# Two linear layers of a network: norms on ScalarE, sums on GpSimd, and two rows in flight

## The chip, the cores and the metric

The kernel runs on one core of one Trainium2 chip, in one launch. The metric is the device time of that launch in microseconds (us): the median of several runs, lower is better.

## What is computed

The network has eight sub-layers that all act on one residual array `x` of 8 x 512 x 256 float32 numbers (batch, sequence, width). Each has the form `x = x + layernorm(f(layernorm(x)))`. This case is about the two whose `f` is a linear layer, the sixth (called A here) and the eighth and last (B):

```python
def _layernorm(x, axis=-1, eps=1e-05):
    m = jnp.mean(x, axis=axis, keepdims=True)
    v = jnp.var(x, axis=axis, keepdims=True)
    return (x - m) / jnp.sqrt(v + eps)

def _L2_ffn_ref(x, CB, SCB, bias):            # layer A
    out = jnp.einsum('bsk,nk->bsn', x, CB)
    return out * (SCB * (1.0 / 127.0)) + bias

def _L3_ffn_ref(x, w_freq_real, w_freq_imag, bias):     # layer B
    w = jax.lax.complex(w_freq_real, w_freq_imag)
    x_freq = jnp.fft.fft(x, axis=-1)
    y_freq = jnp.einsum('bnd,do->bno', x_freq, w)
    return jnp.real(jnp.fft.ifft(y_freq, axis=-1)) + bias
```

## The kernel before, in words

The residual stays in SBUF for the whole launch as `core.X`, 128 partitions x 32 tiles x 256 (`NT` = 32; a row of the batch is `TPB` = 4 tiles of 128 positions). The layers run one after the other, each in a block of its own: all engines meet at its end, and its semaphores are cleared by SP (`Signals.clear`) before the next begins. A block holds one instruction stream per engine, and streams wait for one another by semaphores only.

`linear_layer` (line 3341) is called for A (names `l2f_...` in the profile) and for B (`l3f_...`, with `dft` set and with the output to store). It goes through the batch row by row. For a row `b`:

- VectorE, `front` (stages in `norm_stage` and `front_stage`, lines 125 to 150): `bn_stats` on each of the four tiles of X, `bn_aggr` on each, then the reciprocal root of the variance as a chain of some dozen tiny operations on 128x4 numbers (lines 131 and 99 to 108), each of which waits for the one before, and then four `tensor_scalar` that write the normalised row `xn` (line 150).
- TensorE: eight 128x128 transposes of `xn` into PSUM `pt` (line 187), and then, once ScalarE has copied them to SBUF as `xT` (line 3429), eight matmuls of 256 columns in float32 into PSUM `py` (line 3418). The profile shows a float32 matmul as two instructions, so these are 16.
- VectorE again: A multiplies by the column scale and 1/127 (line 3454); both add the bias, broadcast over the partitions (line 3458), which leaves `y` in SBUF; then `back`: statistics, roots, four `tensor_scalar` into `core.tmp` (line 166) and one 128x1024 sum into X (line 175).

There is one `xn`, one `xT`, one `pt` and one `py`. The order is fixed by the streams: VectorE does the front of row b+1 as soon as row b is turned, and then bias and back of row b; TensorE waits for the front, turns, waits for ScalarE's copy and for VectorE to have read `py`, and multiplies. VectorE's, ScalarE's and TensorE's rows stand in hardware loops (`Fori`). GpSimd has no work in these layers.

Ahead of the rows, B folds the Fourier transforms into the weights: VectorE negates a table (line 3440), TensorE multiplies (line 3394, 32 instructions; line 3404, 16), and VectorE takes the result out of PSUM twice (lines 3442 and 3444). A has nothing to prepare. B stores row b of X by a DMA on SP's queue once row b+1's `py` has been read (line 3379), and its last row in a block of its own at the end.

The MoE layers, elsewhere in the kernel, compute statistics and roots of eight tiles in one chain (lines 1242 to 1250), followed by one more tiny product, -mean times root; ScalarE then normalises with an Identity whose scale and bias are operands of one number per partition (lines 1150 and 2261). The convolution of another layer uses the same instruction on 512 columns that lie in PSUM (line 1740).

Of the kernel before, what the change touches and what calls it, by code (L numbers as in the profile page):

```python
# [7 lines left out]
F32 = mybir.dt.float32  # L8
# [3 lines left out]
ALU = mybir.AluOpType  # L12
# [3328 lines left out]
def linear_layer(core, name, w_dram, scale_dram, bias_dram, dft=None, out_dram=None):  # L3341


    nc = core.nc
    with ExitStack() as ctx:
        sb = lambda n, shape, dt=F32: ctx.enter_context(nc.sbuf_tensor(f"{name}_{n}", shape, dt))
        sem = Signals(nc, ctx, name)
        xn = sb("xn", [P, TPB, DIM])
        xT = sb("xT", [P, KC, SEQ])
        w = sb("w", [P, KC, DIM])  # L3350
        bias = sb("bias", [P, DIM])
        scale = sb("scale", [P, DIM])
        y = sb("y", [P, TPB, DIM])
# [4 lines left out]
        pt = ctx.enter_context(nc.psum_tensor(f"{name}_pt", [P, KC, SEQ], F32))  # L3358
        py = ctx.enter_context(nc.psum_tensor(f"{name}_py", [P, TPB, DIM], F32))
        loaded, w_ready, w_acc = sem("loaded"), sem("w_ready"), sem("w_acc")  # L3360
        xn_ready, turned, xT_ready, y_ready, y_read = (sem(n) for n in ("xn_ready", "turned", "xT_ready", "y_ready", "y_read"))
        chain_dve = sem("chain_dve")
        stored = sem("stored")
        loads = 16 * (5 if dft else 3)
# [3 lines left out]
        def _(sp):  # L3368
            sp.dma_start(bias[:, :], row_of(bias_dram).broadcast_to([P, DIM])).then_inc(loaded, 16)
# [4 lines left out]
            else:  # L3374
                sp.dma_start(w[:, :, :], w_dram.rearrange("(k p) n -> p k n", p=P)).then_inc(loaded, 16)
                sp.dma_start(scale[:, :], row_of(scale_dram).broadcast_to([P, DIM])).then_inc(loaded, 16)
            if out_dram is not None:
                for b in range(BATCH - 1):
                    sp.wait_ge(y_read, b + 2)
                    store_row(sp, core, out_dram, b, stored)  # L3380
                sp.wait_ge(stored, 16 * (BATCH - 1))

        @block.tensor
        def _(pe):
            pe.wait_ge(loaded, loads)
            if dft:

                pe.wait_ge(w_ready, 1)
                for part, terms in enumerate([((0, 0), (1, 1)), ((1, 0), (0, 2))]):
                    for m in range(KC):  # L3390
                        n = 0
                        for wi, ci in terms:
                            for k in range(KC):
                                last = pe.matmul(pt[:, part, m * DIM:(m + 1) * DIM], wf[:, wi, k, m * P:(m + 1) * P],  # L3394
# [5 lines left out]
                for m in range(KC):  # L3400
                    n = 0
                    for part, ci in ((0, 0), (1, 2)):
                        for k in range(KC):
                            last = pe.matmul(py[:, m, :], fw[:, part, k, m * P:(m + 1) * P], cs[:, ci, k, :],  # L3404
# [3 lines left out]
                pe.wait_ge(w_ready, 3)  # L3408

            def row(b):  # L3410
                pe.wait_ge(xn_ready, b + 1)
                transposes(pe, core, xn, pt, turned)
                pe.wait_ge(xT_ready, b + 1)
                if not (isinstance(b, int) and b == 0):
                    pe.wait_ge(y_read, b)
                for j in range(TPB):
                    for k in range(KC):
                        last = pe.matmul(py[:, j, :], xT[:, k, j * P:(j + 1) * P], w[:, k, :], start=k == 0, stop=k == KC - 1)  # L3418
                last.then_inc(y_ready, 1)

            row(0)
            with pe.Fori(1, BATCH) as b:
                row(b)

        @block.scalar
        def _(act):
            def copy_xT(b):
                act.wait_ge(turned, b + 1)
                act.activation(xT[:, :, :], pt[:, :, :], ACT.Copy).then_inc(xT_ready, 1)
            copy_xT(0)  # L3430
            with act.Fori(1, BATCH) as b:
                act.wait_ge(y_ready, b)
                copy_xT(b)

        @block.vector
        def _(dve):
            chain = Chain(dve, chain_dve)
            if dft:
                dve.wait_ge(loaded, loads)
                dve.tensor_scalar(cs[:, 2, :, :], cs[:, 1, :, :], -1.0, None, ALU.mult).then_inc(w_ready, 1)  # L3440
                dve.wait_ge(w_acc, 1)
                dve.tensor_copy(fw[:, :, :, :], pt[:, :, :].rearrange("p a (m n) -> p a m n", m=KC)).then_inc(w_ready, 1)
                dve.wait_ge(w_acc, 2)
                dve.tensor_scalar(w[:, :, :], py[:, 0:KC, :], 1.0 / DIM, None, ALU.mult).then_inc(w_ready, 1)
            front(dve, chain, core, 0, xn, xn_ready)
            chain.restart()

            def row(b, last):
                if not last:
# [110 lines left out]
```

## Time and profile before

| | us |
|---|---|
| median of 3 runs | 6376.76 |
| lowest and highest run | 6374.53, 6377.94 |
| the profiled execution, its own time | 6378.35 |
| its span, from the first to the last instruction | 6376.5 |
| mean granted TensorE clock (1 is full) | 0.837 |

In the profile, PE is TensorE, PEld its weight load, DVE VectorE, ACT ScalarE, POOL GpSimd and SP SyncE, which issues most DMAs. L3418 is line 3418 of the kernel. Times in a timeline count from the start of the span; a row of it may stand for several instructions of one kind (x4), and its second column then runs from the first one's start to the last one's end. Brackets at a row's end tell how long the engine had been idle and what released it. The granted clock is 0.50 at the lower of TensorE's two levels (1.2 GHz) and 1.00 at the upper (2.4 GHz).

### The profile page before, as it was taken

The page shows a single profiled execution, that of the slowest core. Times are in us where ns is not written, and L with a number is a line of the kernel's source. Part 1 is how long each engine was busy: PE and PEld are TensorE (multiplying, and loading weights), DVE is VectorE, ACT ScalarE, POOL GpSimd, SP SyncE. Part 2 cuts the span into 40 slices and gives each one's busy share as a digit, 9 for nine tenths or more (in the row PEclk, how much of TensorE's full clock was granted, in tenths as well). Part 3 has the DMA queues.
Part 4 walks back from the last instruction along what each step waited for, and adds up shares of the span by engine and source line. Part 5 has one row for each costly group of instructions (what it writes and reads, how often), then busy time and mean ns, then how long its engine had stood idle before and what let it go on. Part 6 is the DMA issues. An engine that isn't in the chain of part 4 may idle for free. (4 is left out here: it accounts for less than half of the span.)

```text
span 6376.5 us, 68071 instructions
## 1 busy us (share of the span) xinstructions
PE 4369.1 (69%) x19525; PEld 2303.3 (36%) x19724; DVE 4616.7 (72%) x10426; ACT 2877.2 (45%) x5656; POOL 2875.3 (45%) x2084
## 2 busy tenths in 40 slices
PE   4400100898857998898899884598488887488884
PEld 2200000555533333333333332365234333244443
DVE  6699998554267999999999997412666665555557
ACT  3222222113436666666666652343244443277770
POOL 1289898002336887887888883122311110000000
PEclk7655555898878999999999998699688888699997
DMA  0200000002523444444444444132322220244431
GB/s 32 79 0 0 1 0 0 15 0 62 162 81 116 142 146 137 144 149 146 142 147 150 143 149 145 63 94 78 96 72 64 72 64 17 45 74 71 67 48 34
DMA packets 288202, 517.40 MB, mean 81 GB/s; under 512 B 36815, under 2 KB 197262, under 8 KB 287598
## 3 DMA queue, kind: packets, MB, share of 16 engines
q1 hardware_dynamic: 262510, 467.06, 25.3%
q0 software_dynamic: 12288, 33.57, 1.6%
q10 hardware_dynamic: 13056, 12.59, 0.6%
q8 instruction: 163, 2.67, 0.2%
q14 instruction: 185, 1.52, 0.1%
HBM read 428.82 MB, written 84.28 MB: 80 GB/s over the span
## 5 line engine op out<-in xcount | busy, mean ns | idle before, releaser
L1873 POOL TENSOR_TENSOR scans_G<-scans_G,scans_Cs 128x1024 f32<-128x1024 f32 x512 | 1226.1, 2399 | 357.1 <-DVE scans_G L1949 353.8
L1949 DVE TENSOR_TENSOR_SCAN scans_G<-scans_dA,scans_B 128x1024 f32<-128x1024 f32 x512 | 1169.4, 2284 | 58.9 <-ACT scans_dA L1723 7.0
L1571 PE MATMUL scans_py<-scans_G,ident 128*128 128x512 f32 x2048 | 988.2, 606 | 8.4 <-POOL scans_G L1873 5.6
L1723 ACT ACTIVATE scans_dA<-scans_delta,scans_A 128x511 f32<-128x511 f32 x1024 | 669.1, 717 | 250.3 <-DVE scans_G L1949 248.8
L1941 DVE TENSOR_TENSOR scans_B<-scans_B,scans_du 128x1024 f32<-128x1024 f32 x512 | 617.9, 1207 | 3.0 <-PE scans_B L1559 1.6
L1571 PEld LDWEIGHTS scans_py<-scans_G,ident 128*128 128x128 f32 x2048 | 391.9, 193 | 370.8 <-issue 284.0
L1559 PE MATMUL scans_B<-scans_parts,scans_pick 128*128 128x512 bf16 x940 | 292.2, 386 | 224.2 <-DVE scans_G L1949 218.1
L3283 DVE CUSTOM_DVE_ANT_0 causal_prob<-causal_far,causal_pscore 128x384 f32<-128x384 f32 (+3 forms) x512 | 243.5, 485 | 277.3 <-PE causal_pscore L3046 268.3
L480 PE MATMUL scan_pk<-ident,qkv 64*128 64x64 f32 x384 | 51.9, 317 | 542.9 <-ACT scan_kqv L508 509.9
L525 ACT ACTIVATE scan_seen<-scan_states 128x1024 f32<-128x1024 f32 x128 | 131.1, 1024 | 617.4 <-DVE scan_states L637 470.8
L2808 ACT ACTIVATE lsh_prob<-lsh_pscore,lsh_top 128x512 f32<-128x512 f32 x256 | 175.9, 687 | 459.7 <-DVE lsh_top L2887 458.9
L3183 ACT ACTIVATE causal_prob<-causal_prob,causal_top 128x384 f32<-128x384 f32 (+3 forms) x512 | 286.6, 560 | 159.2 <-DVE causal_top L3283 156.7
L2886 DVE TENSOR_REDUCE lsh_top<-lsh_pscore 128x1 f32<-128x512 f32 x256 | 176.0, 688 | 248.2 <-PE lsh_pscore L2728 247.8
L580 POOL TENSOR_TENSOR tmp<-scan_seen,scan_kqv 128x1024 f32<-128x1024 f32 x128 | 300.5, 2348 | 49.4 <-ACT scan_seen L525 43.0
L2622 POOL TENSOR_TENSOR lsh_tied<-lsh_same,lsh_later 128x512 bf16<-128x512 bf16 x64 | 79.0, 1234 | 539.1 <-DVE lsh_same L2872 538.6
L584 POOL TENSOR_TENSOR tmp<-tmp 128x512 f32<-128x512 f32 (+2 forms) x384 | 303.8, 791 | 30.1
L3053 PE MATMUL causal_pturn<-ident,causal_prob 128*128 128x128 f32 x1280 | 237.6, 285 | 65.7 <-ACT causal_probT L3191 61.8
L1559 PEld LDWEIGHTS scans_B<-scans_parts,scans_pick 128*128 128x128 bf16 x1024 | 80.5, 98 | 546.4 <-DVE scans_G L1949 391.1
L3032 POOL CAST causal_parts<-causal_rest 128x512 bf16<-128x512 f32 x32 | 19.6, 611 | 509.3 <-DVE causal_rest L3274 509.3
L480 PEld LDWEIGHTS scan_pk<-ident,qkv 64*128 64x128 f32 x384 | 44.1, 216 | 551.2 <-ACT scan_kqv L508 516.4
L626 DVE TENSOR_TENSOR scan_prod<-scan_states,scan_kqv 128x256 f32<-128x256 f32 x512 | 190.0, 411 | 57.3 <-ACT scan_prod L519 57.1
L3191 ACT ACTIVATE causal_probT<-causal_pturn 128x384 f32<-128x384 f32 (+3 forms) x512 | 216.5, 423 | 0.7 <-PE causal_pturn L3053 0.7
(470 smaller groups left out, 10323.8 us busy)
## 6 DMA issues: line engine op xcount, KB each, us to landing
scans_Cs<-c_rows SPq DMA_DIRECT2D x512, 512.0 KB, 3.7
lsh_stack<-lsh_query_parts SPq DMA_DIRECT2D x256, 128.0 KB, 3.0
causal_stack<-qk_parts SPq DMA_DIRECT2D x256, 128.0 KB, 6.9
lsh_others<-lsh_angles SPq DMA_DIRECT2D x64, 256.0 KB, 4.2
sorted_x<-scan_blank SPq DMA_DIRECT2D x2, 6144.0 KB
moe_xs<-sorted_x SPq DMA_DIRECT2D x48, 256.0 KB, 3.3
moe_sorted_y<-moe_ys ACTq DMA_DIRECT2D x48, 256.0 KB, 3.7
qk_parts<-causal_parts SPq DMA_DIRECT2D x24, 512.0 KB, 4.2
```

The source lines that it names most:

```text
L580: chain.link(pool.tensor_tensor(times_q[:, :, :, :], seen[:, n % 2 * G:(n % 2 + 1) * G, :, :], kqv[:, h % 2, tokens, 1, :].unsqueeze(2).br ...
L584: chain.link(pool.tensor_tensor(times_q[:, :, :, 0:width], times_q[:, :, :, 0:width], times_q[:, :, :, width:2 * width], ALU.add))
L1559: last = pe.matmul(B[:, s % 2, i, :], pick[:, Q * (s % NQ) + i, :], parts[:, p, :], start=True, stop=True)
L1571: done = pe.matmul(py[:, c % 2, :], core.ident[:, :], G[:, s % REUSE, i, :], start=False, stop=q == NQ - 1 and i == Q - 1)
L1723: done = act.activation(dA[:, s % RING, i, 1:], delta[:, p, c, 1:], ACT.Exp, scale=A[:, side(b), c, Q * q + i:Q * q + i + 1])
L1873: pool.tensor_tensor(G[:, s % REUSE, :, :], G[:, s % REUSE, :, :], Cs[:, s % RING, :, :], ALU.mult).then_inc(hc_ready, 1)
L1941: dve.tensor_tensor(B[:, s % 2, :, :], B[:, s % 2, :, :], du[:, p, c, :].unsqueeze(1).broadcast_to([P, Q, SEQ]), ALU.mult).then_inc(g_read ...
L1949: dve.tensor_tensor_scan(flat(G[:, s % REUSE, :, :]), flat(dA[:, s % RING, :, :]), flat(B[:, s % 2, :, :]), 0.0, ALU.mult, ALU.add).then_i ...
L3053: last = pe.transpose(pturn[:, n % 2, j, :], prob[:, n % 4, j * P:(j + 1) * P], core.ident[:, :])
L3183: act.activation(part, part, ACT.Exp, bias=top[:, n % 4:n % 4 + 1], scale=-1.0, accum_out=total[:, 0, i, h:h + 1]).then_inc(s.exp_ready, 1)
L3191: act.activation(probT[:, (BLOCKS * b + block) % RING, r, 0:i + 1, :], pturn[:, n % 2, 0:i + 1, :], ACT.Copy).then_inc(s.copied, 1)
L3283: dve.tensor_tensor_reduce(out=prob[:, n % 4, 0:width], in0=far[:, h, SEQ - width:], in1=pscore[:, n % 2, 0:width], scale=1.0, scalar=LARG ...
```

## The change

It rewrites `linear_layer` and nothing else.

- ScalarE does both norms' scaling, with Identity, scale = root and bias = -mean x root: `normalise` writes `xn` from X, `finish` writes `tmp` straight from PSUM.
- VectorE keeps statistics and roots. One step (`row_stats_of`) serves the back norm of row b and the front norm of row b+3 together: eight tiles, one chain of roots on 128x8 numbers, and one product for -mean x root. Steps 0 and 1 ahead of the loop serve row 0 and rows 1 and 2.
- The bias is a matmul with one contraction row, ones (1x128) times bias (1x256), added to each of the four products. A's column scale and 1/127 go into the weights, once.
- GpSimd adds `tmp` to X; SP's stores wait for that sum.
- `pt`, `py`, `xT`, `tmp`, the statistics and the roots have two buffers, `xn` three. All loops are written out. TensorE turns row b+1 ahead of the product of row b, ScalarE normalises row b+3, finishes row b, and copies row b+2.
- The bias is loaded last, as 1x256; three semaphores are new.
- In B the statistics of rows 0 to 2 come ahead of the fold, and row 0 is turned ahead of it.

```diff
@@ linear_layer @@
+    AHEAD = 3
-        xn = sb("xn", [P, TPB, DIM])
-        xT = sb("xT", [P, KC, SEQ])
+        xn = sb("xn", [P, AHEAD, TPB, DIM])
+        xT = sb("xT", [P, 2, KC, SEQ])
-        bias = sb("bias", [P, DIM])
+        bias, ones = sb("bias", [1, DIM]), sb("ones", [1, P])
-        y = sb("y", [P, TPB, DIM])
+        tmp = sb("tmp", [P, 2, TPB, DIM])
+        stats, mv, rs = sb("stats", [P, 2, 2 * TPB, 6]), sb("mv", [P, 2, 2 * TPB, 2]), sb("rs", [P, 2, 4, 2 * TPB])
...
                 for b in range(BATCH - 1):
-                    sp.wait_ge(y_read, b + 2)
+                    sp.wait_ge(added, b + 1)
                     store_row(sp, core, out_dram, b, stored)
...
+        @block.gpsimd
+        def _(pool):
+            pool.memset(ones[:, :], 1.0).then_inc(consts, 1)
+            for b in range(BATCH):
+                pool.wait_ge(y_read, b + 1)
+                xb = core.X[:, TPB * b:TPB * (b + 1), :]
+                pool.tensor_tensor(xb, xb, tmp[:, b % 2, :, :], ALU.add).then_inc(added, 1)
...
         def _(pe):
-            pe.wait_ge(loaded, loads)
+            def turn(b):
+                pe.wait_ge(xn_ready, b + 1)
+                wait_from(pe, xT_ready, b - 1)
+                if b == 1 and dft:
+                    pe.wait_ge(w_ready, 2)
+                transposes(pe, core, xn[:, b % AHEAD, :, :], pt[:, b % 2, :, :], turned)
+
+            def product(b):
+                pe.wait_ge(xT_ready, b + 1)
+                wait_from(pe, y_read, b - 1)
+                if b == 0:
+                    pe.wait_ge(w_ready, W_STEPS)
+                for j in range(TPB):
+                    for k in range(KC):
+                        pe.matmul(py[:, b % 2, j, :], xT[:, b % 2, k, j * P:(j + 1) * P], w[:, k, :], start=k == 0, stop=False)
+                    last = pe.matmul(py[:, b % 2, j, :], ones[:, :], bias[:, :], start=False, stop=True)
+                last.then_inc(y_ready, 1)
+
+            turn(0)
+            pe.wait_ge(consts, 1)
+            pe.wait_ge(loaded, LOADS)
...
+            for b in range(BATCH):
+                if b + 1 < BATCH:
+                    turn(b + 1)
+                product(b)
...
         def _(act):
+            def identity(out, src, step, at):
+                return act.activation(out, src, ACT.Identity, bias=rs[:, step % 2, 1, at:at + 1], scale=rs[:, step % 2, 0, at:at + 1])
+
+            def normalise(b, step, at):
+                act.wait_ge(stats_done, step + 1)
+                wait_from(act, turned, b - AHEAD + 1)
+                for j in range(TPB):
+                    last = identity(xn[:, b % AHEAD, j, :], core.X[:, TPB * b + j, :], step, at + j)
+                last.then_inc(xn_ready, 1)
+
             def copy_xT(b):
                 act.wait_ge(turned, b + 1)
-                act.activation(xT[:, :, :], pt[:, :, :], ACT.Copy).then_inc(xT_ready, 1)
+                wait_from(act, y_ready, b - 1)
+                act.activation(xT[:, b % 2, :, :], pt[:, b % 2, :, :], ACT.Copy).then_inc(xT_ready, 1)
+
+            def finish(b, step):
+                act.wait_ge(stats_done, step + 1)
+                wait_from(act, added, b - 1)
+                for j in range(TPB):
+                    last = identity(tmp[:, b % 2, j, :], py[:, b % 2, j, :], step, j)
+                last.then_inc(y_read, 1)
+
+            normalise(0, 0, 0)
             copy_xT(0)
+            normalise(1, 1, 0)
+            normalise(2, 1, TPB)
+            copy_xT(1)
+            for b in range(BATCH):
+                if b + AHEAD < BATCH:
+                    normalise(b + AHEAD, b + 2, TPB)
+                finish(b, b + 2)
+                if b + 2 < BATCH:
+                    copy_xT(b + 2)
...
         def _(dve):
             chain = Chain(dve, chain_dve)
+
+            def row_stats_of(step, tiles):
+                n = len(tiles)
+                for i, tile in enumerate(tiles):
+                    chain.mark(dve.bn_stats(stats[:, step % 2, i, :], tile))
+                chain.wait()
+                for i in range(n):
+                    chain.mark(dve.bn_aggr(mv[:, step % 2, i, :], stats[:, step % 2, i, :]))
+                chain.wait()
+                y, v, half, t = (rs[:, step % 2, i, 0:n] for i in range(4))
+                chain.mark(dve.tensor_scalar(v, mv[:, step % 2, 0:n, 1], LN_EPS, None, ALU.add))
+                rsqrt(dve, chain, y, v, half, t)
+                dve.scalar_tensor_tensor(out=v, in0=mv[:, step % 2, 0:n, 0], scalar=-1.0, in1=y, op0=ALU.mult, op1=ALU.mult).then_inc(stats_done, 1)
+
+            row_stats_of(0, tiles_of(0))
+            row_stats_of(1, tiles_of(1) + tiles_of(2))
+            dve.wait_ge(loaded, LOADS)
...
+            else:
+                dve.scalar_tensor_tensor(out=w[:, :, :], in0=w[:, :, :], scalar=1.0 / 127.0, in1=scale[:, :].unsqueeze(1).broadcast_to([P, KC, DIM]),
+                                         op0=ALU.mult, op1=ALU.mult).then_inc(w_ready, 1)
             chain.restart()
+            for b in range(BATCH):
                 dve.wait_ge(y_ready, b + 1)
+                if b < 2:
+                    dve.wait_ge(xn_ready, b + 1 + b)
+                else:
+                    dve.wait_ge(y_read, b - 1)
+                row_stats_of(b + 2, [py[:, b % 2, j, :] for j in range(TPB)] + (tiles_of(b + AHEAD) if b + AHEAD < BATCH else []))
                 chain.restart()
```

## Rows read from the trace of the kernel before

**Rows 1.** The page, its first line: span of the profiled execution.

```profile
span 6376.5 us, 68071 instructions
```

**Rows 2.** Who waited for whom from 6255 us on: us in total, times, longest.

```profile
PE l3f_pt L187 <- DVE l3f_xn L150: 43.0, 7, 9.0
```

**Rows 3.** Row loop of the last layer: us, busy PE, PEld, DVE, ACT, POOL, clock, DMA, GB/s.

```profile
6268.00:6372.00 104.00, 51.47 (x169) 39.91 (x166) 91.81 (x366) 7.17 (x7) 0.00 (x0) 0.70 0.10 35
```

**Rows 4.** Timeline of the last layer: start us, us, instruction, [idle before <-releaser].

```profile
6267.84 1.04 PE L187 MATMUL l3f_pt<-ident,l3f_xn 128*128 128x128 f32 x8
...
6268.05 1.23 DVE L3458 TENSOR_TENSOR l3f_y<-l3f_py,l3f_bias 128x1024 f32<-128x1024 f32 x1 [0.85 <-PE l3f_py L3418]
...
6268.92 1.02 ACT L3429 ACTIVATE l3f_xT<-l3f_pt 128x1024 f32<-128x1024 f32 x1 [6.50 <-PE l3f_pt L187]
...
6269.30 1.41 DVE L125 BATCH_NORM_STATS2 stats<-l3f_y 128x6 f32<-128x256 f32 x4
...
6269.99 3.72 PE L3418 MATMUL l3f_py<-l3f_w,l3f_xT 128*128 128x256 f32 x16 [1.11 <-ACT l3f_xT L3429]
...
6273.61 1.38 DVE L166 TENSOR_SCALAR tmp<-l3f_y,mv,rs 128x256 f32<-128x256 f32 x4
...
6282.75 1.97 PE L187 MATMUL l3f_pt<-ident,l3f_xn 128*128 128x128 f32 x8 [9.04 <-DVE l3f_xn L150]
...
6285.83 5.80 PE L3418 MATMUL l3f_py<-l3f_w,l3f_xT 128*128 128x256 f32 x16 [1.11 <-ACT l3f_xT L3429]
...
6370.85 1.23 DVE L175 TENSOR_TENSOR X<-X,tmp 128x1024 f32<-128x1024 f32 x1
```

**Rows 5.** Timeline of the first linear layer, its first and last work on VectorE.

```profile
5372.20 1.41 DVE L125 BATCH_NORM_STATS2 stats<-X 128x6 f32<-128x256 f32 x4 [2.58 <-PEq L68]
...
5500.55 1.23 DVE L175 TENSOR_TENSOR X<-X,tmp 128x1024 f32<-128x1024 f32 x1
```

**Rows 6.** Timeline around the start of the last layer.

```profile
6227.54 1.22 DVE L175 TENSOR_TENSOR X<-X,tmp 128x1024 f32<-128x1024 f32 x1
...
6231.43 0.36 SPq L3369 DMA_DIRECT2D l3f_bias<-in_l3f_bias  x1
...
6238.70 0.43 DVE L3440 TENSOR_SCALAR l3f_cs<-l3f_cs 128x512 f32<-128x512 f32 x1 [9.94 <-DMA l3f_cs<-in_l3f_sin]
...
6252.98 0.69 DVE L3444 TENSOR_SCALAR l3f_w<-l3f_py 128x512 f32<-128x512 f32 x1 [3.81 <-PE l3f_py L3404]
```

**Rows 7.** Timeline of the MoE layer: statistics of eight tiles and their use.

```profile
1486.29 2.71 DVE L1242 BATCH_NORM_STATS2 row_stats<-X 128x6 f32<-128x256 f32 x8 [2.82 <-POOL moe_before L1007]
...
1489.71 0.17 DVE L1248 TENSOR_SCALAR row_rs<-row_mv 128x8 f32<-128x8 f32 x1
...
1492.41 4.04 ACT L1150 ACTIVATE moe_xn<-X,row_rs 128x256 f32<-128x256 f32 x8 [20.40 <-DVE row_rs L1250]
```

**Rows 8.** Groups of ScalarE by line and form: count, busy us, mean ns, idle before.

```profile
L1740 ACT ACTIVATE scans_u<-scans_pw,scans_vec,scans_cw 128x512 f32<-128x512 f32 x64 | 49.9, 780 | 111.0 <-POOL scans_u L1827 73.8 <-issue 28.7 <-PE scans_pw L1587 8.4
...
L2251 ACT ACTIVATE moe_ys<-moe_py 128x256 f32<-128x256 f32 x78 | 29.9, 384 | 80.6 <-PE moe_py L2194 80.6
```

**Rows 9.** Groups of GpSimd by line and form.

```profile
L1873 POOL TENSOR_TENSOR scans_G<-scans_G,scans_Cs 128x1024 f32<-128x1024 f32 x512 | 1226.1, 2399 | 357.1 <-DVE scans_G L1949 353.8 <-POOL scans_parts L1843 0.3
```

**Rows 10.** Timeline: VectorE beside GpSimd, in two other layers.

```profile
1191.99 1.97 POOL L709 COPY fin_os<-qkv 128x1024 f32 x1 [34.90 <-PE fin_pt L187]
...
1192.13 1.85 DVE L102 TENSOR_TENSOR rs<-rs 128x4 f32<-128x4 f32 x1
...
1872.70 3.60 POOL L1882 TENSOR_TENSOR scans_pick<-ident_bf 128x2048 bf16<-128x2048 bf16 x1
...
1873.22 0.38 DVE L1383 BATCH_NORM_AGGREGATE row_mv<-row_stats 128x2 f32<-128x6 f32 x4
1873.63 2.69 DVE L1386 TENSOR_SCALAR row_rs<-row_mv 128x4 f32<-128x4 f32 x1
```

**Rows 11.** Timeline of TensorE after a wait, in another layer.

```profile
1198.40 3.78 PE L751 MATMUL fin_py<-fin_wd,fin_mid 128*128 128x256 f32 x8 [3.14 <-DVE fin_mid L849]
```

More of the change, by code:

```diff
@@ L3357, in linear_layer @@
             fw = sb("fw", [P, 2, KC, DIM])
[L3358 to L3361, printed above, removed]
+        pt = ctx.enter_context(nc.psum_tensor(f"{name}_pt", [P, 2, KC, SEQ], F32))
+        py = ctx.enter_context(nc.psum_tensor(f"{name}_py", [P, 2, TPB, DIM], F32))
+        loaded, w_ready, w_acc, consts = sem("loaded"), sem("w_ready"), sem("w_acc"), sem("consts")
+        stats_done, xn_ready, turned, xT_ready, y_ready, y_read, added = (sem(n) for n in "stats_done xn_ready turned xT_ready y_ready y_read added".split())
         chain_dve = sem("chain_dve")
         stored = sem("stored")
-        loads = 16 * (5 if dft else 3)
+        LOADS, W_STEPS = 16 * (5 if dft else 3), 3 if dft else 1
         block = sem.block()
@@ L3393, in _ @@
                             for k in range(KC):
-                                last = pe.matmul(pt[:, part, m * DIM:(m + 1) * DIM], wf[:, wi, k, m * P:(m + 1) * P],
+                                last = pe.matmul(pt[:, 1, part, m * DIM:(m + 1) * DIM], wf[:, wi, k, m * P:(m + 1) * P],
                                                  cs[:, ci, k, :], start=n == 0, stop=n == 2 * KC - 1)
@@ L3403, in _ @@
                         for k in range(KC):
-                            last = pe.matmul(py[:, m, :], fw[:, part, k, m * P:(m + 1) * P], cs[:, ci, k, :],
+                            last = pe.matmul(py[:, 1, m, :], fw[:, part, k, m * P:(m + 1) * P], cs[:, ci, k, :],
                                              start=n == 0, stop=n == 2 * KC - 1)
@@ L3407, in _ @@
                 last.then_inc(w_acc, 1)
[L3408 to L3419, printed above, removed]
@@ L3446, in _ @@
             chain.restart()
-            def row(b, last):
-                if not last:
-                    dve.wait_ge(turned, b + 1)
-                    front(dve, chain, core, b + 1, xn, xn_ready)
+            for b in range(BATCH):
                 dve.wait_ge(y_ready, b + 1)
-                if not dft:
-                    chain.link(dve.scalar_tensor_tensor(out=y[:, :, :], in0=py[:, :, :], scalar=1.0 / 127.0,
-                                                        in1=scale[:, :].unsqueeze(1).broadcast_to([P, TPB, DIM]),
-                                                        op0=ALU.mult, op1=ALU.mult))
-                src = py if dft else y
-                dve.tensor_tensor(y[:, :, :], src[:, :, :], bias[:, :].unsqueeze(1).broadcast_to([P, TPB, DIM]),
-                                  ALU.add).then_inc(y_read, 1)
-                dve.wait_ge(y_read, b + 1)
-                back(dve, chain, core, b, y)
+                if b < 2:
[3 more added lines that the diff above has]
+                row_stats_of(b + 2, [py[:, b % 2, j, :] for j in range(TPB)] + (tiles_of(b + AHEAD) if b + AHEAD < BATCH else []))
@@ L3462, in row @@
                 chain.restart()
-            with dve.Fori(0, BATCH - 1) as b:
-                row(b, False)
-            row(BATCH - 1, True)
 def whole_network(nc, a, out):
```

15 lines of the change are left out of this document (4 added, 11 removed).

## The prediction

> **What bounds the kernel now.** I read the page first, for the span [rows 1], then what the last layer's engines wait for. TensorE's transposes wait 43.0 us for VectorE's normalised rows [rows 2], and in the layer's row loop, from 6268 to 6372 us, VectorE is busy 91.8 of 104 us, TensorE 51.5 and ScalarE 7.2, with GpSimd idle [rows 3]. So VectorE sets the pace, and the timeline shows why: it handles bias, statistics, roots, scaling and sum of each row by itself. From the reading of the first product at 6268.05 to the last sum at 6370.85 lie seven rows and the tail of the eighth, some 14.5 us a row [rows 4]. I call the two linear layers A (the first) and B (the last). A runs from 5372.20 to 5500.55 + 1.23 = 5501.78 us [rows 5], B from 6231.43 to 6370.85 + 1.23 = 6372.08 [rows 4, 6]. I rebuild both layers' chains from measured pieces and compare their ends with these.
>
> **The pieces.** *VectorE, a step of eight tiles.* The MoE layer has this very chain: statistics begin at 1486.29, roots at 1489.71, and ScalarE starts on the result at 1492.41 [rows 7]. That is 3.42 + 2.58 = 6.0 us and 0.1 for the signal. A four-tile step is 6273.61 - 6269.30 = 4.3 for statistics and roots [rows 4], plus 0.2 for the added product, 4.5. The new statistics read PSUM, which no row shows. Below, they cost what SBUF costs; above, 0.04 us more each. I take nothing, since a 1024-column operation reading PSUM and one that reads SBUF both take 1.23 [rows 4].
>
> *ScalarE.* Eight normalising Identities took 4.04 us [rows 7], so four are 2.07. The four of the back norm read PSUM, a form with no row. Four plain 128x256 Copies out of PSUM would take 4 x 0.384 = 1.54 without overlap; an Identity with scale and bias of 512 columns out of PSUM took 0.780 [rows 8], no cheaper than one from SBUF by scale. I take 2.07 and keep 1.5. The copy of the transposes stays 1.02 [rows 4].
>
> *TensorE.* A row's product is 16 instructions in 3.72 us at full clock, 0.2325 each, and transposes are 1.04 [rows 4]. The bias adds four products with one contraction row but 256 columns, eight instructions: 24 x 0.2325 = 5.6. Nearer to nothing if cost went by contraction rows; I take the full price because their number of columns is the same. Starting at half clock the transposes took 1.97 and the product 5.80, that is 2.1 more [rows 4].
>
> *GpSimd.* The sum is a 128x1024 tensor_tensor: 2.40 [rows 9]. It would be 1.23 on VectorE [rows 4]; those are the bounds, and I take the GpSimd row.
>
> *The rest.* The bias DMA shrinks and moves last on SP's queue; in B the matrices were there by 6238.70 [rows 6], and VectorE now comes for them later. SP waits for `added` instead of `y_read` before a store; nothing waits for SP but the next store. Three more semaphores per layer are cleared: the whole gap after the 35-semaphore attention layer is 6231.43 - 6228.76 = 2.67, so at most 0.08 each, 0.4 in both layers. Hops between engines: 0.05 each, a row's five 0.3.
>
> **A wait that the change adds.** GpSimd is idle now; its sums will run beside VectorE's steps. While a GpSimd tensor_tensor ran from 1872.70, VectorE's aggregates took their normal 0.38, but the following tensor_scalar on four columns took 2.69 instead of some 0.2, ending with GpSimd's instruction; a tensor_tensor of four columns took 1.85 beside a GpSimd copy of 1.97 [rows 10]. So statistics and aggregates run on, and the roots stand still until the sum is done. The Trainium skill, page "SBUF — State Buffer", section "SBUF: two separate sides", says the port pair is locked for the whole instruction, against VectorE operations in a two-port mode or with two SBUF inputs. The trace agrees (2.69 and 1.85 us). Without the lock the sum would be the first rival's.
>
> **The new schedule.** Call y(b) the end of row b's product.
>
> *Start of A.* Step 0 ends at 5372.2 + 4.5 = 5376.7, step 1 (two rows) at 5382.8. ScalarE normalises row 1 to 5385.0, TensorE turns it, cold after some 4 us idle, to 5387.0. Only then, by its written order, does it run the product of row 0, cold: 5.6 + 2.1, y(0) = 5394.7. The scaling of the weights (0.7) lies beneath this.
>
> *Start of B.* The statistics go first: step 1 ends at 6231.4 + 4.5 + 6.1 = 6242.0. The weight fold took from the start of the negated table at 6238.70 to 6252.98 + 0.69 = 6253.67, 15.0 us [rows 6]; now it ends at 6257.0. Row 1 is turned beneath its end (6257.3); y(0) = 6262.9.
>
> *The rows.* Row b+2's product needs row b's back norm and row b+2's copy on ScalarE, which come after step b+2, which needs y(b). So the loop spans two rows: 3.42 + w + 2.58 + 2.07 + 2.07 + 1.02 + 5.6 + 0.3 = 17.1 + w, with w the wait for the port. The sum of row b starts 10.3 + w after y(b), the next step starts one period p later. Its roots stand from p + 3.42 to 10.3 + w + 2.4, so w = 9.3 + w - p, which gives p = 9.3; and as p = 8.55 + w/2, w = 1.5. The first pair has no sum beside it. y(6) = y(0) + 17.1 + 18.55 + 18.55 = y(0) + 54.2; row 7 follows at once, 1.04 + 5.6: y(7) = y(0) + 60.8. TensorE works 6.6 of 9.3, with waits of about 2 us; VectorE 6.4 and w; ScalarE 5.2; so none of them is full and the loop sets the pace.
>
> *The end.* y(7), a four-tile step 4.5, 0.8 for row 6's sum, back norm 2.07, sum 2.4, hops 0.2: 10.0 us.
>
> *Sum.* A ends at 5394.7 + 70.8 = 5465.5, 36.3 earlier. B ends at 6262.9 + 70.8 = 6333.7, 38.4 earlier. Together 74.7, less 0.4 for semaphores, 74.3. The profiled execution took 6378.35 (1.85 around its span), so 6304.1; the median of the runs is 1.6 below the profiled one, so **6302**. What follows each layer starts as before, 4.4 us of barrier and last store included.
>
> One rule of the skill speaks against the change. "GPSIMD Engine Reference", section "4.1 Engine selection", sends elementwise sums to VectorE, as about twice as fast. The trace agrees on the ratio (2.40 against 1.23). By it, the sum on VectorE would make each step 1.2 us longer and take w away, so the pace would be about the same.
>
> **Rivals.**
> 1. *Sums and roots miss each other, or do not block.* For: the sum's place slides with every piece, and much of VectorE's work beside GpSimd is undisturbed. Against: the two blocked rows. Then 58.0 + 9.2 instead of 60.8 + 10.0, 3.6 less per layer: 6295.
> 2. *The clock falls in TensorE's waits.* After an idle 3.14 us a product of eight took 3.78 [rows 11], half clock. My waits are 2 us; if the pieces are longer they reach 3. One cold product per pair, 3 x 2.1 and the tail's, 7 per layer: 6316.
> 3. *Half clock throughout.* A row then costs TensorE between 1.97 + 24 x 5.80/16 = 10.7 (a start that is half cold) and 2 x 6.6 = 13.2; I take 12.0, above the pace of the loop. A ends at 5387.0 + 10.0 + 84 + 10 = 5491. In B the fold takes some 7 us more and the product 4.4 more, y(0) = 6274, end 6368. That is 15 us gained: 6362. Against: before, a warm TensorE stayed warm over a wait of 1.1 us between transposes and product [rows 4].
> 4. *The loop closes within one row (slower).* This is also the case that the change does not do what it says: two buffers, but no overlap. Place: ScalarE's queue, if row b+1's product had to wait for row b's back norm. Then p = 17.1, y(7) = y(0) + 119.7, ends 5523.6 and 6391.8: 41.5 later, 6418. It decides from p = 14.0 in A and 14.3 in B, where the ends meet those of before. Against: in the diff, row b+1's copy is issued one turn earlier and product b+1 asks only for row b-1's back norm.
>
> **How the numbers follow.** Forecast 0.61, rival 1 0.15, rival 2 0.18, rival 3 0.02, rival 4 0.04. A measurement of this kernel can tell 0.2%, 12.8 us, from no change. Faster: the forecast and the first two rivals, 0.94; same: 0.02, for the third, which lies 2 us from that bound; slower: 0.04. A back norm of 1.5 shortens the loop 0.6 per pair and the end, 5 in both layers; PSUM statistics of 0.3 more a step add 2 to 3; a sum of 1.2 less removes 8. The low end is rival 1 with the cheap back norm and a little of the sum, 6286. The high end is rival 2 with slower statistics and twice its cold starts in part, 6326.
>
> **What would show it.** Right: y(b) two rows apart by 17.1 and then 18.5; roots of one step a row stretched to 1 to 2.4 us beside the sum of GpSimd; B's first product ended near 6263, A's near 5395; no table load between Identity and Copy; granted clock near 1 from row 1 on. Wrong: rows of a constant 9.7 or more with TensorE never idle (the bias or the clock), products at 10 us, back norms well off 2.07, or a last sum that waits for more than 0.8.

## The result and the profile after

The changed kernel takes **6332.66 us** (median of 5 runs, 6311.19 to 6353.68) against 6374.53 (6367.92 to 6377.94): ratio 0.9935, 95% interval 0.992 to 0.9949. It is faster by 0.65%, 42 us where I forecast 72 to 75, and it lies outside my range of 6286 to 6326. The direction was right, and the size was off by nearly half.

Its profiled execution took 6346.43 us, the second longest of the five, so it shows more of the trouble than the median has. The page's first line, to be set beside that of [rows 1]:

```profile
span 6344.6 us, 68022 instructions
```

First I cut both layers into stretches and compare their busy times and granted clocks with [rows 3]. Columns: stretch, its us, then busy us (instructions) of PE, PEld, DVE, ACT and POOL, granted clock, DMA share, GB/s. The first row is all of A, the sixth all of B.

```profile
5359.78:5483.68 123.90, 102.10 (x256) 59.50 (x256) 50.81 (x269) 38.81 (x72) 18.93 (x9) 0.57 0.01 4
5388.00:5400.00 12.00, 12.00 (x27) 6.73 (x26) 4.46 (x27) 4.79 (x9) 2.35 (x1) 0.50 0.00 0
5400.00:5421.00 21.00, 19.47 (x74) 12.06 (x74) 13.38 (x67) 9.07 (x18) 2.66 (x2) 0.88 0.00 0
5421.00:5434.00 13.00, 12.43 (x26) 6.64 (x27) 4.29 (x25) 5.31 (x10) 4.36 (x2) 0.54 0.01 1
5434.00:5474.00 40.00, 40.00 (x87) 22.88 (x86) 13.40 (x74) 9.56 (x18) 7.03 (x3) 0.50 0.00 0
6216.89:6340.08 123.19, 99.44 (x304) 61.04 (x304) 53.61 (x271) 38.81 (x72) 18.93 (x9) 0.69 0.12 39
6242.00:6262.00 20.00, 17.64 (x75) 10.69 (x73) 10.99 (x50) 5.81 (x10) 2.34 (x1) 1.00 0.00 1
6262.00:6274.00 12.00, 12.00 (x29) 7.34 (x29) 4.23 (x20) 4.79 (x9) 2.35 (x1) 0.50 0.26 87
6274.00:6292.00 18.00, 15.92 (x63) 9.37 (x62) 11.42 (x62) 9.55 (x18) 3.15 (x2) 0.96 0.09 29
6292.00:6330.00 38.00, 37.92 (x79) 20.87 (x79) 11.59 (x67) 9.59 (x19) 8.56 (x4) 0.51 0.16 56
```

VectorE's 91.8 of 104 us [rows 3] have become 13.4 of 40. In its place TensorE is busy 40.00 of 40, **at a granted clock of 0.50**, 1.2 GHz. By the profile it does not idle for a moment, and yet its clock stays down for 40 us. (Busy time counts an instruction from its start to a modelled end, with what it may wait for inside.)

The timeline of TensorE shows what a row then costs. L3408 is the product and L3409 the bias product; columns as in [rows 4].

```profile
5447.87 1.97 PE L187 MATMUL l2f_pt<-ident,l2f_xn 128*128 128x128 f32 x8
5449.63 1.91 PE L3408 MATMUL l2f_py<-l2f_w,l2f_xT 128*128 128x256 f32 x4
5451.48 1.22 PE L3409 MATMUL l2f_py<-l2f_bias,l2f_ones 1*128 1x256 f32 x2
5452.62 2.08 PE L3408 MATMUL l2f_py<-l2f_w,l2f_xT 128*128 128x256 f32 x4
5454.63 1.22 PE L3409 MATMUL l2f_py<-l2f_bias,l2f_ones 1*128 1x256 f32 x2
...
6243.55 0.69 PE L3409 MATMUL l3f_py<-l3f_bias,l3f_ones 1*128 1x256 f32 x2
6244.18 1.13 PE L3408 MATMUL l3f_py<-l3f_w,l3f_xT 128*128 128x256 f32 x4
```

At half clock a tile costs 2.0 + 1.15 us from start to start and the transposes 1.76, so a row costs 14.2 us, hardly less than before the change. At full clock a tile costs 1.06 + 0.63 (last two lines), and a row 7.7.

The stretch at half clock in B begins so:

```profile
6260.32 1.13 PE L3408 MATMUL l3f_py<-l3f_w,l3f_xT 128*128 128x256 f32 x4 [1.63 <-ACT l3f_xT L3456]
6261.38 0.82 PE L3409 MATMUL l3f_py<-l3f_bias,l3f_ones 1*128 1x256 f32 x2
6262.13 2.07 PE L3408 MATMUL l3f_py<-l3f_w,l3f_xT 128*128 128x256 f32 x4
```

TensorE had waited 0.73 us before its transposes and 1.63 before this product. The product starts at full clock, and the clock falls in its second tile. This stretch ends by itself 13 us later. In A the clock falls at this product, which takes 1.55 us where 1.13 is full clock, and in both layers the last such stretch (from 5421 in A, from 6292 in B) goes on to the end of the loop:

```profile
5421.57 1.55 PE L3408 MATMUL l2f_py<-l2f_w,l2f_xT 128*128 128x256 f32 x4 [1.63 <-ACT l2f_xT L3456]
```

The terms of the forecast, for the profiled executions of the change and of the experiment bias_128_rows (below), in us:

| stretch | forecast A / B | change A / B | bias_128_rows A / B |
|---|---|---|---|
| start to y(0) | 22.5 / 31.5 | 27.1 / 32.5 | 21.6 / 31.2 |
| y(0) to y(7) | 60.8 / 60.8 | 88.0 / 81.9 | 62.1 / 60.5 |
| y(7) to last sum's end | 10.0 / 10.0 | 8.9 / 8.9 | 10.5 / 10.5 |
| whole layer | 93.3 / 102.3 | 123.9 / 123.2 | 94.2 / 102.2 |

Before, the layers took 129.6 and 140.6 us. Everything outside the two layers took 6108.1 us before and 6099.3 here, in code that is the same. So 23 us of this execution's gain lie in the layers, and 9 are scatter outside. In the profiled executions of the experiments below that rest took between 6100 and 6129 us, so a single time says little of the two layers; their own spans say more.

### The profile page after: what moved, and what is told of

It reads as the page before. It is cut to its first block and busy times, and to the rows that moved or that the text cites. A ratio compares the mean times of both kernels' runs of the same rounds, so it can differ in the third digit from the quotient of the medians.

```text
span 6344.6 us, 68022 instructions
## 1 busy us (share of the span) xinstructions
PE 4425.0 (70%) x19653; PEld 2317.6 (37%) x19852; DVE 4508.9 (71%) x10123; ACT 2937.0 (46%) x5784; POOL 2910.6 (46%) x2102
## 3 DMA queue, kind: packets, MB, share of 16 engines
q1 hardware_dynamic: 262226, 466.80, 25.5%
q14 instruction: 190, 1.55, 0.1%
```

## The experiments

Each kernel ran beside the kernel before on its chip (medians 6375.01, 6370.82, 6379.78, 6377.40 and 6377.53 in the five sets). Theory **R**: the bias products with one contraction row keep the clock at half. Theory **W**: TensorE's waits lower it, whatever the products (rival 2).

### The change again

> The changed kernel itself, beside the runs that follow. In its profile TensorE works at half clock for most of both layers, 40 of 40 us busy from 5434 to 5474 at a granted clock of 0.50. Theory R (the bias products of one contraction row keep the clock down): the same again, A and B (from the first statistics to the last sum) between 105 and 125 us each, and scattered from run to run by where the clock happens to rise. Theory W (waits of TensorE let the clock fall, the second rival of the prediction): the fall follows a wait, and rows with no wait run at full clock.

6327.9 us (6316.57 to 6354.98), ratio 0.9935, 0.9914 to 0.9957. The runs scatter over 38 us, with mean clocks of 0.837 in the longest and 0.845 in the shortest. The profiled one was the shortest. A's loop from row 1 on:

```profile
5407.66:5459.03 51.37, 46.01 (x184) 27.43 (x184) 32.62 (x165) 25.21 (x47) 14.42 (x7) 1.00 0.00 0
```

Rows of 8.2 to 9.7 us (the last 6.9), clock at 1.00, although TensorE waited before its products, and once as long as where A's clock fell above:

```profile
5418.64 1.13 PE L3408 MATMUL l2f_py<-l2f_w,l2f_xT 128*128 128x256 f32 x4 [1.62 <-ACT l2f_xT L3456]
...
5427.49 1.13 PE L3408 MATMUL l2f_py<-l2f_w,l2f_xT 128*128 128x256 f32 x4 [1.02 <-ACT l2f_xT L3456]
```

A took 96.9 us and B 106.9. In B the clock did fall, as in the change: after waits of 0.72 and 1.63 us it was at half from 6248.7 to 6262, with TensorE busy 14.00 of the 14 us from 6248, and then stayed at full. So the same program has two ways to run: one-row products do not by themselves pull the clock down, and a wait of 1.6 us does not always do it.

### Bias on 128 contraction rows

```diff
-        bias, ones = sb("bias", [1, DIM]), sb("ones", [1, P])
+        bias, ones = sb("bias", [P, DIM]), sb("ones", [P, P])
-            sp.dma_start(bias[:, :], row_of(bias_dram)).then_inc(loaded, 16)
+            sp.dma_start(bias[:, :], row_of(bias_dram).broadcast_to([P, DIM])).then_inc(loaded, 16)
-            pool.memset(ones[:, :], 1.0).then_inc(consts, 1)
+            pool.memset(ones[:, :], 1.0 / P).then_inc(consts, 1)
```

> The bias product with 128 contraction rows (1/128 times the bias on every partition) instead of one; the same instructions, columns and waits. Theory R: the clock stays up after the first row, both layers together about 50 us shorter than in the changed kernel's profile (A near 95, B near 103), time near 6300 and with little scatter. Theory W: nothing changes, A and B near 120. Also to be read: whether a bias pair still takes 0.63 us at full clock, where 0.465 was forecast.

**6303.09 us** (6297.27 to 6305.05), ratio 0.9881, 0.9865 to 0.9898, with as many products of as many columns. The group of bias products, ns min/median/max:

```profile
L3409 PE MATMUL l2f_py<-l2f_bias,l2f_ones x64: 379/379/634, 5383.2 to 5450.2; 128*128 128x256 f32 x64
```

And TensorE after its waits, once in two rows:

```profile
5416.20 1.09 PE L187 MATMUL l2f_pt<-ident,l2f_xn 128*128 128x128 f32 x8 [2.24 <-ACT l2f_xn L3444]
5418.92 1.94 PE L3408 MATMUL l2f_py<-l2f_w,l2f_xT 128*128 128x256 f32 x4 [1.63 <-ACT l2f_xT L3456]
5420.65 1.06 PE L3409 MATMUL l2f_py<-l2f_bias,l2f_ones 128*128 128x256 f32 x2
5421.50 1.53 PE L3408 MATMUL l2f_py<-l2f_w,l2f_xT 128*128 128x256 f32 x4
5422.87 0.59 PE L3409 MATMUL l2f_py<-l2f_bias,l2f_ones 128*128 128x256 f32 x2
```

The clock falls after these waits, too (W), but is back 3 to 6 us after the product's start: within 4 us here, and after some 6 in the products at 5399.57 and 5437.07. A tile then costs 0.87 + 0.43 where it cost 1.06 + 0.63 with one row: the bias products are cheaper and so are the products between them.

The weight loads (PEld) differ as well. First the change at full clock, then bias_128_rows:

```profile
6243.55 0.29 PEld L3409 LDWEIGHTS l3f_py<-l3f_bias,l3f_ones 1*128 1x128 f32 x2 [0.33 <-issue]
6243.55 0.69 PE L3409 MATMUL l3f_py<-l3f_bias,l3f_ones 1*128 1x256 f32 x2
6244.18 0.73 PEld L3408 LDWEIGHTS l3f_py<-l3f_w,l3f_xT 128*128 128x128 f32 x4 [0.33 <-issue]
6244.18 1.13 PE L3408 MATMUL l3f_py<-l3f_w,l3f_xT 128*128 128x256 f32 x4
...
5411.85 0.41 PEld L3409 LDWEIGHTS l2f_py<-l2f_bias,l2f_ones 128*128 128x128 f32 x2
5412.07 0.59 PE L3409 MATMUL l2f_py<-l2f_bias,l2f_ones 128*128 128x256 f32 x2
```

With 128 rows the load starts 0.22 us before its product, beneath the one before. With one row it starts with its product, and so does the next load of 128 rows. A load takes 0.18 to 0.19 us at full clock, and two of them a tile come to about the 0.39 us by which a tile is dearer. So part of what the profile calls busy in the one-row kernels is probably TensorE waiting for weights.

### No bias products

The line of the bias product is taken out; the output lacks the bias.

> The bias products are left out (the bias is not added; layer A's output differs, B's bias is zero). Theory R: full clock from the second row on; and as the loop through ScalarE and VectorE sets the pace, 9.3 us a row, the time is that of the 128-row bias less 1.9 a pair, near 6295. Theory W: TensorE now waits 4 us a row, so the clock falls more often: products of 16 instructions take 5.8 instead of 3.7, and it is no faster than 6310.

6286.53 us (6279.67 to 6295.73), ratio 0.9857, 0.9841 to 0.9874. A took 86.5, B 95.8. In the loop one product of two starts cold (5.87 to 5.94 us against 3.72). W acts here without any one-row product, and does not last.

### Sums on VectorE

GpSimd's loop is removed; VectorE adds row b-1 after the statistics of turn b.

> The sums on VectorE instead of GpSimd, one row late, all else as in the changed kernel. Where TensorE at half clock sets the pace (14.2 us a row) this changes nothing within the scatter, but the end of each layer: the last sum 1.2 instead of 2.4 us, so 0 to 3 us in all. If the port wait mattered as the prediction has it (1.5 a row at full clock), it is a wash too: 1.2 more per step and the wait gone. The root chains beside a sum (up to 1.5 us longer in the changed kernel) keep their 2.5 us.

6335.77 us (6315.7 to 6353.17), ratio 0.9937, 0.9914 to 0.9959: no difference that can be seen, as expected where TensorE at half clock sets the pace. It does here, too: in A it is busy 43.00 of the 43 us from 5398 to 5441, at 0.50. To price the sum, the same edit over bias_128_rows:

> The 128-row bias (6303.1, clock mostly at full) with the sums on VectorE, one row late. With the half clock out of the way this prices GpSimd's sum and its wait for the port alone. Prediction's view: a sum costs VectorE 1.2 us a step, and the roots lose their 1.5 us wait every second row, so the pace of a pair moves by less than 1 us and the last sum is 1.2 us shorter: 6303, plus or minus 6. If the port wait hardly happens with these rows (rival 1), VectorE's 1.2 us per row lies in the loop instead: two sums a pair, 3 pairs, two layers, up to 14 us more: 6312 to 6317.

6299.36 us (6293.27 to 6310.96), ratio 0.9883, 0.9866 to 0.9899: about a wash, as forecast. The reason lies in where the port wait falls. In bias_128_rows:

```profile
5398.69 2.34 POOL L3390 TENSOR_TENSOR X<-X,l2f_tmp 128x1024 f32<-128x1024 f32 x1 [31.49 <-ACT l2f_tmp L3444]
...
5398.84 2.21 DVE L103 TENSOR_TENSOR l2f_rs<-l2f_rs 128x8 f32<-128x8 f32 x1
```

The wait is 2.0 us (2.21 in place of 0.17), but it lies in the step of the row whose product stands behind another one on TensorE anyway.

### Rows or values?

Over bias_128_rows, GpSimd multiplies the bias once by the first column of the identity, and the ones are 1.

> Bias and ones on 128 partitions, but 127 rows of the bias are zero (GpSimd multiplies it once by the first column of the identity) and the ones are 1. If the number of contraction rows decides over the granted clock: as with 128 filled rows, 6303 and rows of 9 to 10 us. If the values that move through the array decide: as with one row, 6328 to 6333 with stretches at half clock while TensorE is never idle.

6302.0 us (6297.99 to 6302.96), ratio 0.9888, 0.9871 to 0.9904, loop as with 128 filled rows. So the contraction rows that the instruction has decide, and what comes with them (the weight loads among it), not the values in them.

### A cheaper bias product: bf16, 128 rows and one

The bias is split into three bf16 parts on three partitions; `ones` is bf16. The second kernel rounds the bias to bf16 on one row, so its low bits are missing.

> The bias split once by GpSimd into three bf16 parts on three partitions, the other 125 rows zero, and added by one bf16 product per tile: four instructions a row in place of eight. Should the bf16 instruction take what one fp32 instruction takes (0.2 us), a row's bias costs 0.9 us in place of 1.7 (128 rows) and 2.5 (one row, full clock). Theory (half clock came from the one-row fp32 products, the rest from TensorE's length): pairs of 17.2 to 18, near the kernel without a bias: 6288 to 6296. If near-empty products hold the clock at half whatever their form: 6315 or more.

> The bias rounded to bf16 (its low bits are left out) and added by one bf16 product with one contraction row per tile. Same instructions as with 128 rows in bf16 apart from the contraction rows. If any one-row product holds the granted clock at half: 6315 to 6333, with rows of over 10 us and TensorE never idle. If what counts is their share of TensorE's time (here some 0.9 of 6.5 us a row in place of 2.5 of 7.7): the same as with 128 rows in bf16, 6288 to 6296.

6297.42 us (6292.25 to 6319.82), ratio 0.988, 0.9864 to 0.9897, and 6302.32 us (6291.31 to 6312.59), ratio 0.989, 0.9873 to 0.9907. Layers of 89.6 and 101.0 us against 95.6 and 103.1. The intervals overlap, and the 128-row execution spent 6129 us outside the layers, so one row in bf16 is not shown to cost anything beyond these two executions; a half clock as long as in the change did not return.

### Bias first

Over bias_128_rows. The bias product opens the accumulation, and waits only for the buffer:

```diff
+                wait_from(pe, y_read, b - 1)
+                for j in range(0, TPB, 2):
+                    pe.matmul(py[:, b % 2, j:j + 2, :], ones[:, :], bias[:, :].unsqueeze(1).broadcast_to([P, 2, DIM]), start=True, stop=False)
                 pe.wait_ge(xT_ready, b + 1)
-                wait_from(pe, y_read, b - 1)
...
-                        pe.matmul(py[:, b % 2, j, :], xT[:, b % 2, k, j * P:(j + 1) * P], w[:, k, :], start=k == 0, stop=False)
-                    last = pe.matmul(py[:, b % 2, j, :], ones[:, :], bias[:, :], start=False, stop=True)
+                        last = pe.matmul(py[:, b % 2, j, :], xT[:, b % 2, k, j * P:(j + 1) * P], w[:, k, :], start=False, stop=j % 2 == 1 and k == KC - 1)
```

> The 128-row fp32 bias, but its products (two of 512 columns a row) open the accumulation and wait only for the free PSUM buffer, so that they run while ScalarE still copies the transposes. Theory: once the clock is up, the loop over two rows sets the pace and all of TensorE's product lies in it; the bias leaves the loop, 1.7 us a pair, three pairs and the last row: about 7 us a layer, and TensorE's idle stretches shrink by as much: 6289, down to 6283 if the cold products go too. Rival: TensorE's total work sets the pace also at full clock (two rows of 5.8 + 1.7 and their cold starts are 17 of 19 us): then the time stays at 6303.

6291.3 us (6287.6 to 6296.94), ratio 0.9865, 0.9849 to 0.9882. The interval overlaps that of bias_128_rows, but the layers of 87.5 and 98.4 us are 6.7 and 3.8 shorter. The bias left the loop.

### Statistics ahead, one-row bias kept

```diff
             for b in range(BATCH):
+                ahead = tiles_of(b + AHEAD) if b + AHEAD < BATCH else []
+                for i, tile in enumerate(ahead):
+                    chain.mark(dve.bn_stats(stats[:, b % 2, TPB + i, :], tile))
                 dve.wait_ge(y_ready, b + 1)
```

> The change as it is (one-row bias products), but VectorE takes the statistics of the four tiles three rows on before it waits for the product, 1.7 us less in the loop. Theory (TensorE at half clock is the bound, it never idles): nothing gained, 6325 to 6335. Rival (VectorE's chain still sets the pace): 1.7 us a pair and a little at the start and end of the loop, 6 to 7 us a layer: 6316 to 6320.

6307.05 us (6294.97 to 6323.49), ratio 0.989, 0.9867 to 0.9913. **A miss of mine**: I expected nothing, and it gained 21 to 26 us. The windows of the two loops say how:

```profile
5402.00:5462.00 60.00, 58.89 (x182) 35.44 (x182) 30.58 (x160) 23.40 (x45) 11.72 (x5) 0.74 0.00 0
6244.44:6288.78 44.34, 39.12 (x160) 23.55 (x160) 31.57 (x139) 24.04 (x45) 12.59 (x6) 1.00 0.18 60
```

B stayed at 1.00 throughout with rows of 8.85 us, and A did not. A shorter chain on VectorE leaves TensorE shorter waits, and the fall, once it comes, is what is dear. In A it came after a wait of only 1.11 us:

```profile
5421.33 1.13 PE L3408 MATMUL l2f_py<-l2f_w,l2f_xT 128*128 128x256 f32 x4 [1.11 <-ACT l2f_xT L3456]
5422.39 0.69 PE L3409 MATMUL l2f_py<-l2f_bias,l2f_ones 1*128 1x256 f32 x2
5423.02 1.77 PE L3408 MATMUL l2f_py<-l2f_w,l2f_xT 128*128 128x256 f32 x4
```

### The change with its waits filled

```diff
+                wait_from(pe, y_read, b - 1)
+                if b:
+                    for n in range(8):
+                        pe.matmul(py[:, b % 2, 0, 0:P], core.ident[:, :], core.ident[:, :], start=True, stop=True)
                 pe.wait_ge(xT_ready, b + 1)
-                wait_from(pe, y_read, b - 1)
```

> The change as it is, one-row fp32 bias, with eight products of the identity with itself (0.9 us at full clock; they write a PSUM tile that the row's own product then overwrites, and nothing reads them) before each product but the first, in the time in which TensorE waits for ScalarE's copy (1.0 to 1.6 us). If the stretches at half clock begin with these waits: they become rare, rows stay near 8.9 us, 6303 to 6318, and the runs lie closer together than 6311 to 6355. If the one-row products keep the clock down by themselves, or the waits for ScalarE's rows matter alone: 6328 or more, since the filling adds 0.9 to 1.7 us to each row at half clock (up to 12 a layer).

6308.91 us (6302.94 to 6313.07), ratio 0.9894, 0.9878 to 0.991, a spread of 10 us in place of 42. A's loop:

```profile
5400.82:5456.12 55.30, 55.26 (x280) 38.03 (x280) 31.56 (x164) 25.51 (x48) 16.12 (x7) 1.00 0.00 1
```

With the same one-row products TensorE is busy 55.26 of 55.30 us at 1.00, in rows of 9.36 us. Work that nobody reads, 1.8 us of it in every row, made the kernel 20 us faster. It does two things at once, though: it fills the wait and it adds products of 128 contraction rows. Which of the two holds the clock was not separated.

### All three, then filled, then with VectorE's sums

All three: bf16 bias, its products first, statistics ahead. Filled: twelve products of the identity before TensorE's wait for ScalarE's rows 3, 5 and 7. Last, the sums on VectorE, one row late.

> bf16 bias on 128 partitions, its products first, and the statistics of the row ahead before the wait. The pair of rows was 17.6 us with the bf16 bias; less 1.1 for its products and 1.7 for the statistics: 14.8, so y(7) - y(0) falls from 57.6 to some 48, and each layer ends 9.5 us earlier: 6278. VectorE's own work, two rows of 6.4 us, is then 12.8 of 14.8, so a wait for the port of 1.5 us can just be borne; if it comes in every row, VectorE is full and the gain is half of that, 6287.

> The kernel all_three, in which TensorE still waits 2.2 to 2.4 us for ScalarE's rows once in two rows and then runs its transposes warm but its next product at 6.2 us in place of 3.7. Here twelve products of the identity with itself (they write a transposes' buffer that the true transposes then overwrite; nothing reads them) stand before that wait, for rows 3, 5 and 7. If it is the idle stretch that costs the clock: the 6.2 us products become 3.7, some 2.9 us a pair with their bias products; VectorE's own work and its waits for the port (12.6 + 3.3 = 15.9 us a pair, before 17.05) then bound the pair, so 1.1 to 2.9 us for each of three pairs, 3.5 to 8.7 a layer: 6283, down to 6273. If the clock falls for another reason: products stay at 6.2 us, and the time at 6290, plus up to 3 where the filling delays a late row.

> The kernel all_three_wait_filled with the sums on VectorE, one row late. There the roots stood 2.1 us for the port beside each of GpSimd's sums in layer A, against 1.23 us for a sum on VectorE itself. If VectorE's time with these waits set the pace (46.8 busy of 53.2 us): 0.9 us a row, 6 to 7 us a layer less: 6275. If the cold products that are left (4.9 us in place of 3.7, one in two rows) and the loop set it: within 3 us of 6288.

| kernel | median (runs) | ratio, interval | A / B |
|---|---|---|---|
| all_three | 6290.36 (6288.18 to 6294.97) | 0.9865, 0.9848 to 0.9881 | 87.7 / 96.9 |
| all_three_wait_filled | 6288.43 (6279.2 to 6296.43) | 0.9856, 0.9838 to 0.9874 | 85.2 / 95.7 |
| filled_sum_on_vector | **6274.51** (6261.52 to 6279.98) | 0.9834, 0.9817 to 0.985 | 76.1 / 87.5 |

all_three missed its 6278: it is no faster than bias_first_128_rows. What was taken off TensorE became wait, and the clock took it back:

```profile
5395.60 1.18 PE L187 MATMUL l2f_pt<-ident,l2f_xn 128*128 128x128 f32 x8 [2.23 <-ACT l2f_xn L3460]
...
5397.42 1.03 PE L3419 MATMUL l2f_py<-l2f_bias_bf,l2f_ones 128*128 128x512 bf16 x2 [0.63 <-ACT l2f_tmp L3460]
...
5397.51 2.29 DVE L103 TENSOR_TENSOR l2f_rs<-l2f_rs 128x8 f32<-128x8 f32 x1
5398.32 6.16 PE L3425 MATMUL l2f_py<-l2f_w,l2f_xT 128*128 128x256 f32 x16
```

6.16 us for a product that takes 3.72. Filling turned three such products of A into two of 4.9 to 5.0, but gave the time to VectorE, whose roots now stood 2.1 us beside each sum of GpSimd: a gain of 2 us that these runs cannot tell from none. With the sums on VectorE that wait is gone, and the gain is 14 us, as expected; the intervals overlap, but the layers are 9.1 and 8.2 us shorter:

```profile
5388.09:5435.18 47.09, 41.95 (x246) 35.41 (x244) 41.59 (x197) 27.89 (x53) 0.00 (x0) 1.00 0.00 1
```

TensorE and VectorE are both busy for nearly 42 of 47 us, at full clock. This kernel beats both the kernel before (by 1.66%) and the change (6332.66).

## Why the prediction was right or wrong

**What bounded the kernel before, and what the change does to VectorE: right.** VectorE's chain was the bound, and the chain of statistics and roots, moved as described, cost what the rows said: eight-tile statistics 1.43 + 1.39 us, so PSUM is no dearer than SBUF; back norm 1.90 to 1.94 (forecast 2.07, at least 1.5); sum on GpSimd 2.34 (2.40); copy 1.02; no table load between Identity and Copy. The overlap of two rows works, so rival 4 is out.

**Start and end: right, once the clock is.** The fold in B ended 25.5 us after the layer's start (forecast 25.6), and y(7) to the end took 8.9 and 10.5 us around my 10.0: with the port wait in the tail or without.

**The failed step: the bias product on TensorE ("24 x 0.2325 = 5.6"), and with it rival 3 at 0.02.** I priced a bias product by the rate of the products of 128 rows. That is right for a bias of 128 rows (0.43 a pair of instructions, 0.865 for the four between, 5.2 a row) and wrong for one contraction row: 0.63 + 1.06, that is 6.8 a row at full clock, and 12.4 at half clock. It was the second price that cost the forecast: with its loop at full clock A took 96.9 us (same_again), 3.6 over my 93.3, and with half clock 123.9. I had the mechanism as rival 3, with a row of 10.7 to 13.2 us (measured 14.2) and 6362 for a kernel at half clock throughout. I gave it 0.02, because a warm TensorE had stayed warm over a wait of 1.1 us [rows 4]. That row comes from a product of 128 rows, and says nothing of one with one-row products in it. What happened lies between the forecast and rival 3: half clock in 65 of A's 86 us from 5388 on (three of the stretches above) and 50 of B's 88 from 6242 on, in the profiled execution. "Granted clock near 1 from row 1 on", my sign of being right, did not come.

**Shown:** with 128 contraction rows and the same number of instructions the change takes 6303, my forecast of 6302, with the layers at 94.2 and 102.2 us (forecast 93.3 and 102.3). Rows that hold zeros do as well. In the loops, half clock of 13 us or more came only with the one-row fp32 products (in the profiles of the change, same_again, sum_on_vector and statistics_ahead_one_row), and each time it began at a wait. **Not shown:** what about these products does it. Their contraction rows and their weight loads, which nothing hides, changed together in every run.

**But the forecast's schedule was not the one that made 6303.** I had 17.1 us for a pair and 1.5 for the port, 18.55. In bias_128_rows pairs take 19.4, 18.1 and 19.4: from y(0) at 5388.59 to the next product's start at 5399.57 are 11.0 us, and the product, cold, takes 8.4 (in the next pair 11.0 and 7.2). So the port wait is real, 2.0 us where I had 1.5, but off the path (w was wrong in place, half of rival 1), and rival 2's cold product, one in two rows, stands where I had put it. Nor are there transposes between the last two products, since row 7 is turned ahead of row 6's product: y(6) to y(7) took 5.2 us, not 6.6. Errors of about 2 us each way cancel, so that 6303 met 6302 is in part luck. Rival 2's price for the cold product, 2.1, measured 3.2 and 2.0.

**The Trainium skill.** The trace has TensorE busy 40.00 of 40 us at 0.50. The skill's page "TensorE: Matmul & The Clock Gate", section "What's actually happening", ties the clock to how busy TensorE has been; by that, a TensorE that never idles should have been at full clock. By the profile's busy time the trace disagrees. It can't settle whether the rule fails, since that time holds the weight loads that nothing hides; but who reads the profile's 40.00 of 40 as "busy, so at full clock" is wrong here. Of "GPSIMD Engine Reference", section "4.1 Engine selection", which sends sums to VectorE, I wrote that here the pace would be about the same. That held where the wait for the port lay off the path (6303.09 and 6299.36), and failed where VectorE's chain set the pace (6288.43 and 6274.51).

**What stays open.** Which wait brings the clock down: 1.62 us left it at 1.00 in one execution, 1.63 us in the same layer of the same program and 1.11 us in another kernel did not. Whether the contraction rows or the weight loads keep it down. And whether the filled products work by filling or by their contraction rows.

## What to carry to other kernels

A bias as a product with ones on one partition is small in work, not in cost. Give it 128 contraction rows, and let it open the accumulation while TensorE waits for its operand. Where TensorE works near its limit in short bursts, forecast a row at both clocks, and ask which wait separates them: time taken off TensorE is given back if it turns into a wait, and then idle work in that wait can pay. Move work to GpSimd only where VectorE's small operations beside it are off the path; its sum took 2.3 us, and held VectorE's roots for 2.

## What the runs showed of the hardware that was not expected

- TensorE without an idle moment in the profile, and at half clock: 40.00 of 40 us busy at 0.50, with one-row fp32 bias products in each tile. The same in sum_on_vector, 43.00 of 43. With 128 rows, filled or zero, the clock was back within 6 us of a product that started cold.
- A bias pair with one contraction row takes 0.63 us from start to start at full clock, with 128 rows 0.43; the four products before it take 1.06 against 0.87. With one row the weight loads at each change between the two kinds start with their products, with 128 rows 0.22 us ahead.
- The kernel before scatters by 10 to 20 us in a set of runs and the change by 38 to 42. With its waits filled it scatters by 10. A wide spread can be the sign of a layer with two ways to run, but need not be: bias_bf16_128_rows spread over 28 us, and its longest run had short layers.
